# A fused attention and ternary feed-forward kernel: two kinds of loads change places between the SyncE and the GpSimd DMA queue

### What is the reference?

```python
x = x + attn(layernorm(x), w_qkv, w_out)      # 16 heads of 64, causal window of 128
x = x + ffn(layernorm(x), W1, b1, W2, b2)

def bitlinear(x, W, b):                       # W1 is 4096x1024, W2 is 1024x4096
    w_scale = clip(mean(abs(W)), EPS)
    Wq = clip(round(W / w_scale), -1, 1) * w_scale
    x_scale = clip(max(abs(x), axis=-1), EPS)
    xq = clip(round(x * (127 / x_scale)), -128, 127) * (x_scale / 127)
    return xq @ Wq.T + b

def ffn(x, W1, b1, W2, b2):
    return bitlinear(gelu(bitlinear(x, W1, b1)), W2, b2)
```

### What was edited?

The loads of `xin` go from GpSimd's queue to SyncE's. The loads of `wstage`, 256 of 256 KB, go from SyncE's queue to GpSimd's. The stores of x1 and y stay on GpSimd's queue, and the stores of W2's transposed pieces (`w2td`) and the later loads of x1 stay on SyncE's. Buffers, sizes, waits and the order of emission are unchanged.

```diff
@@ -261,7 +261,7 @@
         for t0 in range(min(2, nt)):
-            xin_ld[t0] = dma("pool", xin[t0 % 2], xc[t0 * T:(t0 + 1) * T, :], dX)
+            xin_ld[t0] = dma("syncq", xin[t0 % 2], xc[t0 * T:(t0 + 1) * T, :], dX)
@@ -347,7 +347,7 @@
                 slot = pst["ndma"] % 4
                 pst["ndma"] += 1
-                ld = dma("syncq", wstage[slot], prep_src(task[0], task[1]),
+                ld = dma("pool", wstage[slot], prep_src(task[0], task[1]),
                          dP[slot], waits=[pst["stg_rd"][slot]])
@@ -910,7 +910,7 @@
                 xin_ld[t + 2] = dma(
-                    "pool", xin[t % 2], xc[(t + 2) * T:(t + 3) * T, :],
+                    "syncq", xin[t % 2], xc[(t + 2) * T:(t + 3) * T, :],
                     dX, waits=[(sV, ms[("res", t)]), (sA, ms[("xln", t)])])
```

### What did one profiled run look like?

One profiled execution on the slowest core, in us unless ns is written; L12 is line 12 of the kernel. 1 busy time (PEld: TensorE's weight loads), 2 busy tenths in 40 slices (PEclk: granted clock), 3 DMA queues, 4 the chain that ended last, 5 costly groups with the idle time before them and its releaser, 6 DMA issues.

```text
span 3090.8 us, 40292 instructions; the slowest of 8 cores (3076.7 to 3090.8 us)
## 1 busy us (share of the span) xinstructions
PE 2232.1 (72%) x13196; PEld 1078.4 (35%) x13196; DVE 1963.0 (64%) x3711; ACT 1067.9 (35%) x2064; POOL 66.5 (2%) x100
## 2 busy tenths in 40 slices
PE   0376677667666667666664888888888888888886
PEld 0133333333333333333332333333333333333332
DVE  1245545544556565656565777777778777787774
ACT  1255545545544444444442222222222222222221
POOL 0000000000000000000000000000000000000000
PEclk9977887787776878787876999999999999999998
DMA  4222222212212121223233100000000000000000
GB/s 153 95 77 77 68 69 69 77 61 77 71 55 66 58 69 55 79 72 93 72 93 113 75 19 24 28 28 28 24 18 28 28 28 27 15 28 28 28 21 14
DMA packets 94338, 170.65 MB, mean 55 GB/s; under 512 B 41138, under 2 KB 41394, under 8 KB 93619
## 3 DMA queue, kind: packets, MB, share of 16 engines
q1 hardware_dynamic: 75264, 92.30, 10.0%
q0 software_dynamic: 13824, 50.34, 4.7%
q10 hardware_dynamic: 5044, 25.44, 2.3%
HBM read 126.09 MB, written 41.95 MB: 54 GB/s over the span
## 4 chain that ended last, share of the span: by engine, by line
PE 58%; ACT 13%; DVE 11%; DMA 8%; issue 8%; ACTq 0%; DVEq 0%; POOL 0%; POOLq 0%; SPq 0%
PE psC L1196 15%; PE psA L987 8%; PE psB L987 8%; PE psA L559 5%; DMA xin<-xc 5%; ACT hqT L1179 4%; PE psC L790 4%; PE psB L559 4%; ACT probsT L748 3%; DVE wqch L430 2%; ACT probs L686 2%; DMA wstgB<-wqkv 2%; ACT qT L612 1%; PE psA L979 1%; DVE sgnA L421 1%
## 5 line engine op out<-in xcount | busy, mean ns | idle before, releaser
L1196 PE MATMUL psC<-W2qT,hqT 128*128 128x512 bf16 x2048 | 482.4, 387 | 121.5 <-ACT hqT L1179 121.5
L1196 PEld LDWEIGHTS psC<-W2qT,hqT 128*128 128x128 bf16 x2048 | 191.0, 99 | 363.6 <-issue 165.3
L1011 DVE TENSOR_REDUCE cells<-h_sb 128x1 f32<-128x1024 f32 x128 | 150.2, 1213 | 173.2 <-ACT h_sb L1004 173.2
L987 PE MATMUL psA<-W1qT,xqT 128*128 128x512 bf16 x1024 | 255.9, 395 | 0.0
L987 PE MATMUL psB<-W1qT,xqT 128*128 128x512 bf16 x1024 | 243.2, 380 | 0.0
L959 DVE TENSOR_TENSOR tib<-t1a,tfb 128x1024 f32<-128x1024 f32 x160 | 196.0, 1225 | 17.0 <-DVE tfb L958 0.5
L766 PE MATMUL psC<-probsT,v_hist 128*64 128x128 bf16 x1024 | 75.2, 289 | 181.2 <-ACT probsT L748 181.2
L577 DVE CAST k_sb<-psB 128x1024 bf16<-128x1024 f32 x32 | 39.2, 1225 | 235.9 <-PE psB L559 235.9
L1179 ACT ACTIVATE hqT<-psF 128x1024 bf16<-128x1024 bf16 x64 | 65.5, 1024 | 325.6 <-PE psF L1169 325.6
L1179 ACT ACTIVATE hqT<-psD 128x1024 bf16<-128x1024 bf16 x64 | 65.5, 1024 | 322.1 <-PE psD L1169 322.1
L634 PE MATMUL psA<-kT_hist,qT 64*128 64x128 bf16 x512 | 63.5, 261 | 142.7 <-ACT probs L686 141.5
(11 more groups left out here) (161 smaller groups left out, 3778.1 us busy)
## 6 DMA issues: line engine op xcount, KB each, us to landing
wstage<-w SPq DMA_DIRECT2D x256, 256.0 KB, 2.9
xin<-xc POOLq DMA_DIRECT2D x32, 512.0 KB, 5.0
x1sp<-x1b POOLq DMA_DIRECT2D x32, 512.0 KB, 3.0
y<-outbuf POOLq DMA_DIRECT2D x32, 512.0 KB, 4.2
x1b<-x1sp SPq DMA_DIRECT2D x22, 512.0 KB, 3.3
w2td<-w2st SPq DMA_DIRECT2D x64, 128.0 KB, 2.1
W2qT<-w2td ACTq DMA_DIRECT2D x4, 2048.0 KB, 12.8
wstgA<-wqkv ACTq DMA_DIRECT2D x8, 768.0 KB, 4.7
```

What stands on the lines that cost most here:

```text
L987: e.matmul(out=p[:, nn * 512:(nn + 1) * 512], lhsT=xqT[:, cc * 128:(cc + 1) * 128], rhs=W1qT[:, cc * HF + jj * 1024 + nn * 512: cc * HF + ...
L1011: op("dve", lambda e, jj=j, c=cl: e.tensor_reduce(out=c[:, FH + jj:FH + jj + 1], in_=h_sb[:, jj * 1024:(jj + 1) * 1024], axis=AX.X, op=ALU ...
L1196: pv = op("pe", lambda e, nn=n, kk=k: e.matmul(out=psC[:, nn * 512:(nn + 1) * 512], lhsT=hqT[:, kk * 128:(kk + 1) * 128], rhs=W2qT[:, kk * ...
```

### How long did it take before?

| what | value |
|---|---|
| time, median of 2 runs | 3094.88 us |
| the profiled execution's own time | 3092.39 us |
| its span on the slowest core | 3090.8 us |
| TensorE busy | 2232.1 us, 72% |
| VectorE busy | 1963.0 us, 64% |
| ScalarE busy | 1067.9 us, 35% |
| GpSimd busy | 66.5 us, 2% |
| `xin` loads, of the chain that ended last | 5% |
| mean granted TensorE clock, 8 cores | 0.865 to 0.870 |

### Faster or slower?

The edit hardly moved the run time (-0.24%).

| what | before | changed |
|---|---|---|
| time, median | 3095.65 us (32 runs) | 3088.19 us (33 runs) |
| ratio, 95% interval | 1 | 0.9976 (0.9965 to 0.9987) |
| the profiled execution's own time | 3092.39 us | 3087.95 us |
| its span on the slowest core | 3090.8 us | 3086.4 us |
| TensorE busy | 2232.1 us | 2250.8 us |

The change made the kernel 0.24% faster, 7.5 us, where 25 us were forecast. 3088.19 us lies in the stated range, but the gain is three tenths of the one forecast.

What follows compares the result with a forecast made beforehand. The prediction took each attention tile's handover as bound by a latency chain (residual add, input load, next statistics), not a busy engine. Sum: 3094.9 - 27.3 + 2 = 3070 us, range 3048 to 3093 us.

Steps and rivals of the forecast that it cites:

- VectorE's whole wait for the load: Attention stage: VectorE's wait for the input load, 27.3 us in 29 tiles, was all to come off the time.
- the condition itself: The forecast time of 3070 us was to hold only if TensorE's granted clock stays as it is.
- the next limit: Attention tile shown: the gain stops at VectorE's copy of V, which ends at 865.85, so this tile gains 1.6 us.
- 3.3 us from issue to landing: Attention stage: time of a 512 KB load on SyncE's queue; issued at about 861.0, it would land near 864.5.
- the old 5.0: Attention stage: the input load might still take 5.0 us on SyncE's queue, then landing at 866.
- The 115.0 us of ScalarE's waits: Attention stage: ScalarE's waits for the load, not counted as gain because its exponentials then wait for VectorE's maxima.
- The way to the other side: GpSimd's 256 new issues, 0.53 us each, hold VectorE: 136 us added, 3203 us; given little, slower by over 2% 0.04.
- the price of moving the weight loads: Moving the 256 weight loads to GpSimd's queue was to give back 2 us of the gain.
- the slack of the four staging buffers: Attention stage: each weight load is used a full round of four buffers after issue, covering longer latency within the slack.
- where the forecast said nothing would change: The feed-forward stage, which the forecast called untouched and gave no term in the sum.

### Why was the forecast right on the wait and wrong on the time?

**Main cause, and the step that failed: TensorE's granted clock took back most of what the earlier load gave.** The forecast took VectorE's whole wait for the load, 27.3 us, off the time, and named the condition itself: if the granted clock stays as it is. It put nothing on the failing of that condition, and it failed. In the softmax part of every tile TensorE waits for ScalarE's exponentials (4.6 us a tile before, 141.5 us in 31 tiles) and then runs sparsely; its clock falls from 2.4 to 1.2 GHz there and returns only about when the next tile's query projection runs, 29.0 us after the residual add in the first 14 tiles and 35.9 us in later ones before the change, 29.7 and 36.5 us after it. With the load's wait gone the projection began earlier, and more of it fell in the half-speed stretch. Over 30 tiles it began 27.6 us earlier in sum (896.2 to 868.6 us) and lasted 18.9 us longer (151.8 to 170.7 us), for the same matmuls. With redundant matmuls that keep the clock up in both kernels the projection stayed at 111 us and the same change brought 21 us in place of 7.5 (two and three runs). And where 22 us of VectorE work were put ahead of the statistics in the changed kernel, the projection became 11.1 us shorter and the time grew by 8.4 us only. So the gain was there, and most of it reached the end only in the kernels whose clock was kept up.

**Right: the wait and the next limit.** The load came soon enough, and VectorE's wait for it fell from 27.3 to 3.0 us. The forecast reckoned with 3.3 us from issue to landing, taken from loads of x1 that run in the other stage, or with the old 5.0; it was 4.6, and with the copy of V as the next limit that did no harm. The 115.0 us of ScalarE's waits fell only to 73.9, also without harm, as forecast: ScalarE's next wait, for VectorE's statistics, grew from 32.8 to 47.7 us, so VectorE was later than it anyway.

**Right in outcome: GpSimd's issues do not hold VectorE.** The way to the other side, that they would, was priced at 136 us. The 256 issues took 137.5 us on GpSimd's sequencer, and VectorE's busy time went from 1963.0 to 1960.1 us.

**Mis-sized: the price of moving the weight loads, taken as 2 us.** With the input loads moved and the weight loads left on SyncE's queue, the time was 0.9953 of the kernel before, against 0.9976 with both moved, so the price was about 7 us. In the attention stage, where the forecast looked at the slack of the four staging buffers, the two kernels differ by 1.0 us. About 4 us arose where the forecast said nothing would change, at the start of the feed-forward stage: the first load of x1 was issued 0.13 us behind a 2 MB load of another queue in place of 0.22 us ahead of it, and VectorE got it 9.4 to 12.5 us after the issue in place of 3.4 to 5.1. The stretch between the stages grew by less, from 27.3 to 31.4 us, because before the change it had been W2's loads that ended last there, and x1 had 0.8 to 4.8 us to spare. With the load of x1 put ahead again the stretch went back to 28.0 us. The later issue comes with the weight loads (left on SyncE's queue, x1's load was 0.26 us ahead), but why is open, and so are 2.7 us of the difference that the traces show in the feed-forward stage, no more than single cores differ by.

**The sum, repaired** (medians of the cores): attention 1489.1 to 1481.3 us, -7.8; between the stages 27.3 to 31.4, +4.1; feed-forward 1387.0 to 1388.3, +1.3; the start of the kernel, up to the first residual add, 182.1 to 180.4, -1.7. Together -4.1 us, where the median core's span fell by 5.8 us and the run medians by 7.5.

The Trainium skill, "TensorE: Matmul & The Clock Gate", section "HAM oscillation — how this bites in real kernels", describes TensorE falling to the lower level in every turn of a loop that waits for data, so that each turn starts slow. This trace agrees in the effect: once the stage runs, the clock is at 0.50 for 17 to 34 us in every tile of 44 to 54 us. The wait is another one here, for ScalarE's exponentials and not for a DMA. The page's section "Part 1: The HAM clock gate" holds the price of one such ramp to be small. Here it recurs in each tile, and holding the clock up made the kernel before 56 us faster (3095.65 to 3039.3 us), even with 1168 matmuls more by the two pages.

The Trainium skill, "DMA: Bandwidth & Descriptors", section "Issuing engines are not separate DMA queues", says that DMAs of all engines run on the same 16 DMA engines and interleave. The traces fit that: 2 MB loads of ScalarE's queue and a 512 KB load of SyncE's got in each other's way. They add what the page does not say, that 0.35 us in the order of issue were worth 6 to 7 us of latency to the small one.

### What carries over to other kernels?

Before a shorter wait is booked as a gain, look at the granted clock between that wait and the next dense block of matmuls: where the clock comes back inside that block, an earlier start is paid for at half speed, and most of the gain can go (18.9 of 27.6 us here). Keeping TensorE busy through its idle stretches, even with redundant matmuls, was worth more than the change itself (56 us against 7.5), and with it the change brought 21 of the 25 us forecast. When a stage starts, ask which of its loads ends last, since only a delay of that one counts in full. When DMAs change queues, check the order of issue wherever a small urgent load meets a large one, in other stages too.

### What was not expected of the hardware?

- A delay can be mostly free. 0.68 us of redundant VectorE work in each of 32 tiles, 22 us in all, lengthened the attention stage by 8.4 us, because the projection got 11.1 us shorter. In the last 15 tiles, which turn weights ternary, the mean period stayed at 50.8 to 50.9 us with the load's wait, without it, and with the delay.
- On its new queue the input load landed in 4.6 us, only 0.4 us sooner than before (5.0), and the store of x1, now issued behind it and on the other queue, took 5.3 us in place of 3.0. Most of the load's gain came from its earlier issue (1.35 us after the residual add's start in place of 2.35, in the tile compared), not from a faster path.
- The same load of x1 with the same bytes took 3.4 to 5.1 or 9.4 to 12.5 us, by whether it was issued 0.22 us ahead of a 2 MB load or 0.13 us behind it.
